# A schedule table: attention steps moved to other chunks of the convolution they run between

### Which function is being tuned?

```python
for _ in range(3):                      # L0
    t = relu(conv3x3(x, w1) + b1)       # "conv0"
    x = x + (1/3) * (conv3x3(t, w2) + b2)   # "conv1"
x = relu(x)
# L1: 8 heads of 8 channels, N = 64*64 pixels
q, k, v = split(einsum('oc,bchw->bhwo', qkv_w, x))
k, v = ln(k), ln(v)                     # over the 8 channels of a head: std with ddof=1
kv = einsum('bhnd,bhne->bhde', k, v) / N
ret = einsum('bhnd,bhde->bhne', q, kv) + x
out = gelu(o2_w @ gelu(o1_w @ ret) + x)
```

### Which lines change?

Only the table `LATE` changes. Each tuple holds the gaps of a step's repetitions in order: OUTER 2 of image 0 stands behind chunk 8 before, and behind chunk 9 after. The steps' code, their order within a kind, the tables of the last pair and all buffers are the same.

```diff
 LATE = {n: [] for n in range(NC)}
 for _kind, _img, _gaps in (
-        (PROJECT, 0, (0, 0, 1, 1, 3, 3, 4, 4)), (DEVIATION, 0, (3, 5)), (INVERT, 0, (4, 6)),
-        (NORMALISE, 0, (5, 6, 7, 7, 8, 10, 10, 11)), (OUTER, 0, (6, 7, 8, 8, 10, 11, 11, 12)),
-        (FOLD, 0, (13, 14, 15, 16)), (PROJECT, 1, (14, 14, 15, 15, 17, 17, 18, 18)),
-        (DEVIATION, 1, (16, 19)), (INVERT, 1, (17, 20)), (NORMALISE, 1, (19, 20, 21, 22, 23, 24, 25, 28)),
-        (OUTER, 1, (20, 21, 22, 23, 24, 25, 28, 29)), (UP, 0, (21, 22, 24, 25)), (DOWN, 0, (22, 24, 25, 28)),
-        (FOLD, 1, (30, 31, 32, 33)), (UP, 1, (33, 34, 35, 36)), (DOWN, 1, (34, 35, 36, 37))):
+        (PROJECT, 0, (2, 2, 3, 3, 3, 4, 4, 6)), (DEVIATION, 0, (3, 6)), (INVERT, 0, (3, 7)),
+        (NORMALISE, 0, (6, 6, 7, 7, 7, 7, 8, 12)), (OUTER, 0, (8, 9, 9, 9, 10, 12, 13, 13)),
+        (FOLD, 0, (15, 16, 18, 19)), (PROJECT, 1, (13, 13, 13, 14, 14, 14, 15, 15)),
+        (DEVIATION, 1, (14, 17)), (INVERT, 1, (15, 19)), (NORMALISE, 1, (19, 19, 20, 21, 21, 22, 24, 26)),
+        (OUTER, 1, (21, 23, 23, 23, 23, 24, 27, 27)), (UP, 0, (22, 23, 25, 26)), (DOWN, 0, (23, 24, 27, 28)),
+        (FOLD, 1, (28, 29, 30, 32)), (UP, 1, (33, 33, 34, 34)), (DOWN, 1, (34, 34, 35, 35))):
     for _k, _gap in enumerate(_gaps):
         LATE[_gap] += steps(_kind, _img, _k) + (steps(FINISH, _img, _k) if _kind == DOWN else [])
```

### What does the profiler show before the change?

The page is one execution under the profiler, slowest core; times in us unless marked ns, Lnnn a source line. Parts: engine busy times, 40 slices in busy tenths (PEclk is TensorE's granted clock), DMA queues, the critical chain, the costliest instruction groups (busy, mean ns, idle before and its releaser), DMA issues.

```text
span 1857.6 us, 25175 instructions
## 1 busy us (share of the span) xinstructions
PE 1670.8 (90%) x8955; PEld 1493.6 (80%) x8955; DVE 1221.1 (66%) x2275; ACT 776.8 (42%) x1386; POOL 85.7 (5%) x107
## 2 busy tenths in 40 slices
PE   7999998899988999889998899988999889999876
PEld 6999887788877888778887788877888778888764
DVE  6657666666675667656766567665686657776575
ACT  3334534245342554325443254432544325443344
POOL 0000000000000000000000000000000000000000
PEclk9999999999999999999999999998999999999987
DMA  6121411134112331124212242122421222122112
GB/s 111 35 46 30 85 23 33 36 55 82 23 35 46 59 67 23 35 46 76 51 23 40 40 80 46 23 40 40 80 46 25 50 44 43 23 43 49 34 35 46
DMA packets 149188, 85.94 MB, mean 46 GB/s; under 512 B 136652, under 2 KB 136652, under 8 KB 149068
## 3 DMA queue, kind: packets, MB, share of 16 engines
q0 software_dynamic: 13824, 50.34, 15.0%
q1 hardware_dynamic: 135164, 33.82, 10.0%
q10 hardware_dynamic: 80, 0.15, 0.0%
HBM read 17.17 MB, written 16.78 MB: 18 GB/s over the span
## 4 chain that ended last, share of the span: by engine, by line
PE 55%; DVE 25%; issue 10%; ACT 8%; ACTq 0%; DVEq 0%; DMA 0%
PE bank L974 19%; PE bank L933 10%; PE bank L935 9%; PE bank L934 9%; PE bank L1023 3%; ACT t_eo L503 2%; DVE y L868 2%; DVE dx L785 2%; DVE y L865 2%; DVE sums L768 2%; PE bank L1011 1%; DVE kv L823 1%; DVE x_lo L664 1%; PE bank L1013 1%; PE bank L1012 1%
## 5 line engine op out<-in xcount | busy, mean ns | idle before, releaser
L974 PE MATMUL bank<-v_all,fw 128*128 128x256 f32 x2304 | 528.7, 388 | 19.9 <-DVE v_all L754 10.1
L933 PE MATMUL bank<-x_hi,w_hi 128*128 128x448 f32 (+2 forms) x1440 | 528.2, 367 | 3.5 <-DVE x_lo L664 3.3
L974 PEld LDWEIGHTS bank<-v_all,fw 128*128 128x128 f32 x2304 | 441.6, 194 | 92.8 <-ACT m L521 19.6
L934 PE MATMUL bank<-x_lo,w_hi 128*128 128x448 f32 (+2 forms) x1440 | 516.2, 358 | 0.0
L935 PE MATMUL bank<-x_hi,w_lo 128*128 128x448 f32 (+2 forms) x1440 | 516.1, 358 | 0.0
L933 PEld LDWEIGHTS bank<-x_hi,w_hi 128*128 128x128 f32 x1440 | 278.7, 194 | 22.8 <-issue 4.5
L934 PEld LDWEIGHTS bank<-x_lo,w_hi 128*128 128x128 f32 x1440 | 278.0, 193 | 16.8
L935 PEld LDWEIGHTS bank<-x_hi,w_lo 128*128 128x128 f32 x1440 | 277.1, 192 | 15.9
L503 ACT ACTIVATE t_eo<-bank,b_col 128x384 f32<-128x384 f32 (+2 forms) x240 | 141.1, 588 | 315.4 <-PE bank L935 314.7
L739 DVE TENSOR_TENSOR steps_q<-t_eo 128x1344 f32<-128x1344 f32 x96 | 120.3, 1253 | 133.8 <-ACT t_eo L503 133.7
L795 DVE TENSOR_TENSOR x_lo<-x_res,x_hi 128x1024 fp32r<-128x1024 f32 x64 | 78.3, 1223 | 145.0 <-ACT x_hi L529 144.7
(11 more groups left out here) (131 smaller groups left out, 1998.8 us busy)
## 6 DMA issues: line engine op xcount, KB each, us to landing
x_res<-dx POOLq DMA_DIRECT2D x96, 512.0 KB, 4.7
x_in<-in_x SPq DMA_DIRECT2D x64, 256.0 KB, 6.1
out<-y_out SPq DMA_DIRECT2D x120, 128.0 KB, 2.6
out<-v_all SPq DMA_DIRECT2D x8, 128.0 KB, 2.7
x_res<-in_L_conv_w ACTq DMA_DIRECT2D x1, 144.0 KB, 2.8
x_res<-in_L_conv_w SPq DMA_DIRECT2D x1, 144.0 KB, 4.6
b_col<-in_L_conv_b SPq DMA_DIRECT2D x4, 0.2 KB, 2.8
g<-in_L_conv_o_w SPq DMA_DIRECT2D x3, 16.0 KB
```

Of the source, the lines that this page charges most:

```text
L933: mm(ps, lhs[0], rhs[0], start=first, stop=False)
L934: mm(ps, lhs[0], rhs[1], start=False, stop=False)
L974: last = mm(ps, fw[:, q, 1 - stack, :], v_all[:, KEPT.index(q), g0 + stack:g0 + stack + size, :], start=stack == 0, stop=stack == 1)
```

### How long did it take before?

| | |
|---|---|
| time, median of 3 runs | 1862.11 us (1859.04 to 1863.19) |
| the profiled execution | 1859.72 us, span 1857.6 us |
| TensorE matmul (PE) busy | 1670.8 us, 90% of the span |
| VectorE (DVE) busy | 1221.1 us, 66% |
| ScalarE (ACT) busy | 776.8 us, 42% |
| chain that ended last, by engine | PE 55%, DVE 25%, issue 10%, ACT 8% |
| mean granted TensorE clock | 0.966 of full speed |

### What did the forecast say?

The prediction took TensorE to bound the loop, idling mostly in waits inside the attention's steps: 1862 us less 93 us of waits and 4 us of clock gave 1765 us, with 1740 to 1805 us holding it 8 times in 10.

### What happened to the run time?

Run time went down by 10.6%.

The changed kernel takes 1665.13 us (1664.34 to 1665.97) against 1862.65 us before, a ratio of 0.894 (95% interval 0.893 to 0.896): 197.5 us less. The forecast was 1765 us with a range of 1740 to 1805 us, so the direction was right and the size about half of what came.

A forecast was written before the change was run, and what follows sets the result against it.

The forecast's parts named there:

- the waits at OUTER, UP and FOLD 1: TensorE's waits in seven attention iterations: 71.3, 32.7 and 20.0 us, 124.0 us together, of which 93 us would be gained.
- The reading of the order on VectorE: FOLD 3's writes queue behind chunk 33's sum; following chunk 32's planes instead, they should let UP's wait go altogether.
- only the distance between maker and user grows: In the loop, no engine's work is removed or added; the change only moves users further behind their makers.
- a quarter, 31 us, would come back as other waits: At pairs still one chunk apart, or as waits for planes, 31 of the 124.0 us would return, leaving 93 us.
- the clock would give back 4 us: Behind the UP wait, 24 matmuls lost 1.7 us in each of seven iterations, 12 us, of which 4 were counted.
- the 97 us forecast: The gain taken off 1862 us for the whole kernel: 93 us of waits and 4 us of clock.
- The strongest way to the other side: ScalarE and VectorE wait for each other in gaps 3 and 34, emptying banks late: about 1870 us; slower 0.07.

### Why the prediction had the direction right and half the size

**The main cause.** TensorE bounds the loop, and before the change it waited 143.0 us in seven iterations, mostly for results of VectorE that it wanted one chunk or less after they were ordered; those waits fell to 3.1 us. TensorE's busy time fell by another 53.9 us (1670.8 to 1616.9 us with the same 8955 matmuls). About 41 us of that are the falls of the granted clock behind the waits, 21 in the loop before and none after; the other 13 us are probably the overlap of neighbouring matmuls that each wait broke, which is an estimate and was not tested. Together that is 193.8 us of the 195.4 us by which the profiled span shrank.

**That the waits at OUTER, UP and FOLD 1 would go: right.** The 124.0 us that these three had in the loop are at zero. Moving only OUTER one chunk later in the old kernel took its own waits from 71.3 to 3.2 us and the time down by 70 us, although other waits grew. Putting OUTER back to one chunk behind NORMALISE in the new kernel cost 52 us, and putting the last FOLD of image 1 back by one chunk cost 48 us. The reading of the order on VectorE was right as well: the FOLD's writes now end half a microsecond before UP asks for them, because they stand behind the planes of chunk 32 and not behind the sum of chunk 33. What the prediction said too narrowly is that only the distance between maker and user grows. FOLD 0 and FOLD 1 are one chunk apart before and after, and yet their wait of 20.0 us is gone: FOLD 0 moved from behind chunks 13 and 30, where VectorE has a sum or planes to make first, to behind chunks 15 and 28, where it has neither. In the timeline of the kernel after, VectorE's copy for image 1 now ends at 928.59, 2.3 us before TensorE asks for it.

```profile
928.38 0.21 DVE L832 COPY outer_sb<-bank 65x64 f32<-65x64 f32 x1
930.86 0.33 PE L1035 MATMUL bank<-v_affine,outer_sb 65*64 65x64 f32 x2
```

**That a quarter, 31 us, would come back as other waits: wrong.** The prediction expected it at the pairs that stay one chunk apart and at the planes. Nothing came back there. The loop's only wait left is 3.1 us for planes, where the old kernel had 9.3 us, and two other waits of conv1 (7.1 and 2.6 us) went too, so 19.0 us of waits that the sum had left out shrank by 15.9 us. The fear was not empty: with OUTER alone moved, 12.4 us did come back as a longer wait for ScalarE. There ScalarE sat idle for 4.76 us until VectorE had the sum for a FINISH of image 0, and emptied the convolution's bank only behind it. That wait is gone in the whole change, and it stayed away with PROJECT, DEVIATION and INVERT put back; so the moves of the other steps removed it. That the move of DOWN and FINISH of image 0 did it is likely, but was not tried alone.

**That the clock would give back 4 us: the term that was most mis-sized.** It gave back about 41 us. The prediction saw one fall in an iteration, behind the UP wait, priced it at the 1.7 us that one group of 24 matmuls lost, 12 us over seven iterations, and then counted a third. Two things were missing. The fall behind the UP wait slows more than that group: UP's own matmuls took 0.63 us where they take 0.39 us in the new kernel. And it was one of 21 falls in the loop; the 14 others stood behind waits of OUTER and FOLD 1 and cost about 23 us.

The price of the UP wait's fall was measured alone. With that one wait restored in the new kernel and left idle the kernel took 1713.48 us; with the same wait filled by ten matmuls of no use it took 1695.78 us. That is 17.7 us over seven iterations, 2.5 us each time, half as much again as the 1.7 us. The Trainium skill's page "TensorE: Matmul & The Clock Gate" describes, in its section "HAM oscillation — how this bites in real kernels", waits for DMA between groups of matmuls, behind each of which the next group starts at the lower clock; this trace agrees for a wait for VectorE, with 7.13 us for 24 matmuls behind the UP wait and 5.34 us without it.

The errors all had one sign: 31 us for what did not come back, 15.9 us for the waits left out, 37 us for the clock (41 less 4) and 13 us of busy time that the sum had no term for, 97 us on top of the 97 us forecast.

**The strongest way to the other side: did not happen.** The prediction feared that ScalarE and VectorE would wait for each other at PROJECT, DEVIATION with INVERT, and DOWN with FINISH, so that convolution banks were emptied late. Three PROJECTs in one gap, and DEVIATION and INVERT where they stand now, cost TensorE nothing: with these rows of the table put back to their old chunks the time was 1665.39 us, the same as the changed kernel's 1665.13 us. At DOWN with FINISH the loop after has no wait of TensorE either. The mechanism itself was real, but in the old table: there TensorE waited 7.1 us for a bank that ScalarE emptied late, and 19.5 us once OUTER alone was moved.

**What stays open.** OUTER put back and FOLD put back account for 52 and 48 us, taken one at a time. How the other half of the gain divides among NORMALISE, the earlier FOLDs, UP and DOWN was not measured.

### What carries over to other kernels?

Where engines run fixed lists in program order, list for each wait of the bounding engine what the maker's engine has ahead of the result in its own list, and move the user behind that, or the maker ahead of it; one chunk at one step was worth 48 us here. Count such a wait twice on TensorE where the granted clock falls behind it: once for its length, and once for the matmuls that run at the lower clock. Look for such falls over the whole loop and not in one place: seven of 21 were priced here. Do not write off a share of the removed waits to pairs that stay close; look at each of them for what its maker has to do first. FOLD 0 and FOLD 1 stayed one chunk apart and lost their 20.0 us of waiting.

### What did the runs show of the hardware that was not expected?

Ten matmuls of no use in a wait of 4.67 us made the kernel 17.7 us faster than the idle wait, because the granted clock behind it stayed at 1.00 instead of falling to 0.53 in the next 4 us slice. Not every wait is followed by a fall: in the old kernel the slices behind a wait of 2.64 us at OUTER show 0.59, and those behind one of 3.00 us, some 19 us later, show 1.00. The same wait of 2.6 us has a fall behind it in five of the seven iterations, a wait of 2.27 us at FOLD 1 in two of them, and the one of 4.67 us at UP in all seven. The length of a single wait therefore does not tell its price; the slices behind it do.
